# Attention over 200 items: tiles of 32 batches in 12800-byte runs, and a part of the query product on GpSimd

## What was changed

A tile becomes 32 batches times 4 parts of 50 items, so that each partition gets one run of 12800 bytes for keys and one for values, and a tile alone now fills the 1.6 MB that a pair filled. A round is 4 such tiles, still 128 batches. The mask is loaded on 128 partitions, one batch each: the first round's alone, those of the other 15 rounds in one transfer. It is scaled and biased while it is cast, and VectorE reads it from PSUM. ScalarE copies the query to SBUF, and GpSimd multiplies the first 12 items of each partition by it while VectorE multiplies the other 38; VectorE sums all 50. The small loads at the start move from SyncE's queue to ScalarE's, and the wait for the stored output moves to just before the next one is written.

```diff
-    PARTS = 8
+    PARTS = 4
     TB = P // PARTS
     LI = L // PARTS
-    ROW = LI * D
-    HT, ST, RT = 2, 4, 8
-    HALVES = RT // HT
+    RT, ST, GR = 4, 2, 2
     ROUNDS = B // (TB * RT)
     LEAD = 3
+    PI = 12
...
-    keys_v = keys.rearrange("b (o i) d -> (b o) (i d)", o=PARTS).rearrange(
-        "(c t p) x -> c p t x", p=P, t=HT)
-    values_v = values.rearrange("b (o i) d -> (b o) (i d)", o=PARTS).rearrange(
-        "(c t p) x -> c p t x", p=P, t=HT)
-    RUN_PARTS = 8
-    RUN = RUN_PARTS * LI
-    MP = P // RUN_PARTS
-    mask_v = mask.rearrange("(r t m) (q x) -> r (m q) t x", t=RT, m=TB, x=RUN)
+    assert COLS * TB == P and RT * TB == P and RT * LI <= 512 and ROUNDS * P == B
+    keys_v = keys.rearrange("b (o i) d -> (b o) (i d)", o=PARTS).rearrange("(c p) x -> c p x", p=P)
+    values_v = values.rearrange("b (o i) d -> (b o) (i d)", o=PARTS).rearrange("(c p) x -> c p x", p=P)
+    mask_v = mask.rearrange("(r b) x -> b r x", b=P)
...
-        mask_raw = sb("mask_raw", [MP, RT, RUN], int32)
-        mask_f = sb("mask_f", [MP, RT, RUN])
-        place = sb("place", [MP, RUN_PARTS, P])
-        mask_bias = sb("mask_bias", [P, 2, ST * LI])
...
-            def load_mask(r, first):
-                if not first:
-                    sp.wait_ge(mask_cast, r)
-                sp.dma_start(mask_raw[:, :, :], mask_v[r]).then_inc(mask_in, 16)
+                if not first:
+                    sp.wait_ge(summed, RT * (r - 1) + j + 1)
+                sp.dma_start(key_sb[j][:, :, :].rearrange("p i d -> p (i d)"),
+                             keys_v[RT * r + j]).then_inc(keys_in[j], 16)
...
+            sp.dma_start(mask_raw[:, 0, :], mask_v[:, 0, :]).then_inc(mask_in, 16)
             load_keys(0, 1, True)
             sp.dma_start(target_sb[:, HEAD:, :], target_rest).then_inc(target_rest_in, 16)
             sp.dma_start(wv_sb[:, :], w_value).then_inc(wv_in, 16)
-            for j in range(2, LEAD):
-                load_keys(0, j, True)
-            load_mask(1, False)
+            load_keys(0, 2, True)
+            sp.dma_start(mask_raw[:, 1:, :], mask_v[:, 1:, :]).then_inc(mask_rest_in, 16)
...
+            def multiply(r, j):
+                k, h = j // ST, j % ST
+                pool.wait_ge(keys_in[j], 16 * (r + 1))
+                if h == 0:
+                    pool.wait_ge(query_copied, GR * r + k + 1)
+                nc.gpsimd.tensor_tensor(
+                    key_sb[j][:, 0:PI, :], key_sb[j][:, 0:PI, :],
+                    query_sb[:, k, h * D:(h + 1) * D].unsqueeze(1).to_broadcast([P, PI, D]),
+                    ALU.mult).then_inc(first_multiplied, 1)
+            def spread_weights(r, j, first):
+                k, h = j // ST, j % ST
+                pool.wait_ge(exps_ready, RT * r + j + 1)
+                if not first:
+                    pool.wait_ge(cross_ready, RT * (r - 1) + j + 1)
+                nc.gpsimd.tensor_tensor(
+                    spread[:, j, :, :], weights[:, k, h, :].unsqueeze(2).to_broadcast([P, LI, TB]),
+                    own[:, :].unsqueeze(1).to_broadcast([P, LI, TB]), ALU.mult).then_inc(spread_ready, 1)
+                if h == ST - 1:
...
+            def body(r, first, left):
+                multiply(r, 2)
+                spread_weights(r, 0, first)
+                multiply(r, 3)
+                spread_weights(r, 1, first)
+                if left:
+                    multiply(r + 1, 0)
+                spread_weights(r, 2, first)
+                if left:
+                    multiply(r + 1, 1)
+                spread_weights(r, 3, first)
+            multiply(0, 0)
+            multiply(0, 1)
...
-                        q = query[k][:, h * HT * D:(h + 1) * HT * D].rearrange("p (t d) -> p t d", t=HT)
-                        nc.vector.tensor_tensor(key_sb[j][:, :, :, :], key_sb[j][:, :, :, :],
-                                                q.unsqueeze(2).to_broadcast([P, HT, LI, D]),
+                            dve.wait_ge(query_copied, step + 1)
+                        q = query[k][:, h * D:(h + 1) * D]
+                        nc.vector.tensor_tensor(key_sb[j][:, PI:, :], key_sb[j][:, PI:, :],
+                                                q.unsqueeze(1).to_broadcast([P, LI - PI, D]),
                                                 ALU.mult).then_inc(multiplied, 1)
-                        dve.wait_ge(multiplied, half + 1)
-                        nc.vector.tensor_reduce(out=dots[:, k, h * HT * LI:(h + 1) * HT * LI],
-                                                in_=key_sb[j][:, :, :, :].rearrange("p t i d -> p (t i) d"),
+                        dve.wait_ge(multiplied, tile + 1)
+                        dve.wait_ge(first_multiplied, tile + 1)
+                        nc.vector.tensor_reduce(out=dots[:, k, h * LI:(h + 1) * LI], in_=key_sb[j][:, :, :],
                                                 axis=AX.X, op=ALU.add).then_inc(summed, 1)
...
                     nc.vector.scalar_tensor_tensor(
                         out=scores[:, k, :, :].rearrange("p t i -> p (t i)"), in0=dots[:, k, :], scalar=SCALE,
-                        in1=mask_bias[:, k, :], op0=ALU.mult, op1=ALU.add).then_inc(masked, 1)
+                        in1=mask_ps[:, k * ST * LI:(k + 1) * ST * LI], op0=ALU.mult,
+                        op1=ALU.add).then_inc(masked, 1)
...
+            def copy_query(r, k, first):
+                act.wait_ge(query_ready, GR * r + k + 1)
+                if not first:
+                    act.wait_ge(first_multiplied, RT * (r - 1) + ST * (k + 1))
+                nc.scalar.copy(query_sb[:, k, :], query[k][:, 0:ST * D]).then_inc(query_copied, 1)
...
+                nc.scalar.activation(mask_f[:, :], raw, ACT.Copy, bias=-MASKED, scale=MASKED).then_inc(mask_cast, 1)
...
-                for x in range(RUN_PARTS):
-                    last = nc.tensor.matmul(mask_ps[:, 0:RT * LI], place[:, x, :],
-                                            mask_f[:, :, x * LI:(x + 1) * LI], start=(x == 0), stop=(x == RUN_PARTS - 1))
+                for t in range(RT):
+                    for x in range(PARTS):
+                        last = nc.tensor.matmul(mask_ps[:, t * LI:(t + 1) * LI], place[:, t, x, :],
+                                                mask_f[:, x * LI:(x + 1) * LI], start=(x == 0),
+                                                stop=(x == PARTS - 1))
...
                 for i in range(LI):
-                    q = i % COLS * TM
-                    last = nc.tensor.matmul(
-                        cross[j % 2][q:q + TM, 0:TD], spread[:, j, i, :, :].rearrange("p t m -> p (t m)"),
-                        value_sb[j][:, :, i * D:(i + 1) * D], start=(i < COLS), stop=(i >= LI - COLS))
+                    q = i % COLS * TB
+                    last = nc.tensor.matmul(cross[j % 2][q:q + TB, 0:D], spread[:, j, i, :],
+                                            value_sb[j][:, i * D:(i + 1) * D], start=(i < COLS),
+                                            stop=(i >= LI - COLS))
                 last.then_inc(cross_ready, 1)
```

More of the change, by code:

```diff
@@ L74, in sem @@
             return ctx.enter_context(nc.semaphore(name))
-        key_sb = [sb(f"key{j}", [P, HT, LI, D]) for j in range(HALVES)]
-        value_sb = [sb(f"value{j}", [P, HT, LI * D]) for j in range(HALVES)]
-        mask_raw = sb("mask_raw", [MP, RT, RUN], int32)
-        mask_f = sb("mask_f", [MP, RT, RUN])
-        place = sb("place", [MP, RUN_PARTS, P])
-        mask_bias = sb("mask_bias", [P, 2, ST * LI])
[L83 to L91, removed]
+        key_sb = [sb(f"key{j}", [P, LI, D]) for j in range(RT)]
+        value_sb = [sb(f"value{j}", [P, LI * D]) for j in range(RT)]
+        mask_raw = sb("mask_raw", [P, ROUNDS, L], int32)
+        mask_f = sb("mask_f", [P, L])
+        place = sb("place", [P, RT, PARTS, P])
+        query_sb = sb("query_sb", [P, GR, ST * D])
+        dots = sb("dots", [P, GR, ST * LI])
+        scores = sb("scores", [P, GR, ST, LI])
+        peak = sb("peak", [P, GR, SQ])
+        peak_t = sb("peak_t", [P, GR, SQ])
+        batch_peak = sb("batch_peak", [P, GR, SQ // PARTS])
+        shift = sb("shift", [P, GR, SQ])
+        weights = sb("weights", [P, GR, ST, LI])
+        weight_sum = sb("weight_sum", [P, GR, ST])
+        spread = sb("spread", [P, RT, LI, TB])
         sum_spread = sb("sum_spread", [P, RT, TB])
         recip = sb("recip", [P, 1])
-        crossed = sb("crossed", [P, 2, TD])
+        crossed = sb("crossed", [P, 2, D])
         mixed = sb("mixed", [D, P])
@@ L107, in target_attention @@
         ones = sb("ones", [P, 1])
-        fold = sb("fold", [P, TM])
+        fold = sb("fold", [P, TB])
         query = [ps("query0"), ps("query1")]
@@ L114, in target_attention @@
         mask_ps = ps("mask_ps")
[L117 to L120, removed]
+        keys_in = [sem(f"keys_in{j}") for j in range(RT)]
+        values_in = [sem(f"values_in{j}") for j in range(RT)]
+        mask_in, mask_rest_in, weights_in, wv_in, target_in, target_rest_in = (
```

(148 more changed lines are left out.)

35 lines of the change are left out of this document (10 added, 25 removed).

## What the kernel has to compute

```python
B, L, D = 2048, 200, 64          # float32; mask is int32, 0 or 1
q = target_key @ W_target.T
k = einsum('bld,ed->ble', item_keys, W_item)
v = einsum('bld,ed->ble', item_values, W_value)
scores = einsum('bd,bld->bl', q, k) / sqrt(D)
scores = scores + -1e8 * (1.0 - mask)
w = softmax(scores, axis=1)
out = einsum('bl,bld->bd', w, v)
```

## Baseline

| | before |
|---|---|
| time, median of 3 runs | 540.27 us (538.75 to 543.47) |
| time of the profiled execution | 543.49 us |
| its span in the trace | 541.3 us |
| VectorE busy | 481.8 us (89%) |
| TensorE matmul busy | 359.3 us (66%) |
| TensorE weight load busy | 311.4 us (58%) |
| ScalarE busy | 118.0 us (22%) |
| GpSimd busy | 108.4 us (20%) |
| DMA queue of SyncE, share of 16 engines | 98.4% |
| moved | 212.61 MB, mean 393 GB/s |
| SyncE waiting to reload a key buffer until VectorE has summed it | 183.6 us |
| mean granted TensorE clock | 0.656 |

### Profiler output for the unedited kernel

One profiled execution on the slowest core, in us unless ns is written; L12 is line 12 of the kernel. 1 busy time (PEld: TensorE's weight loads), 2 busy tenths in 40 slices (PEclk: granted clock), 3 DMA queues, 4 the chain that ended last, 5 costly groups with the idle time before them and its releaser, 6 DMA issues.

```text
span 541.3 us, 10449 instructions
## 1 busy us (share of the span) xinstructions
PE 359.3 (66%) x4051; PEld 311.4 (58%) x4051; DVE 481.8 (89%) x308; ACT 118.0 (22%) x439; POOL 108.4 (20%) x104
## 2 busy tenths in 40 slices
PE   1849576684858586684856929668386673946755
PEld 1638475674747575564745728556365563845644
DVE  0999999999999999998998989989898898888990
ACT  3411213022222203122111221212221131111202
POOL 1022203022222203122220221302222021220212
PEclk9999657576756556555656675665575576576759
DMA  8999999999999999999999999999999999999991
GB/s 308 393 417 394 416 417 381 419 383 419 396 407 418 385 417 382 417 418 380 417 381 419 416 386 419 386 419 395 408 418 386 418 387 417 416 386 417 416 400 37
DMA packets 39962, 212.61 MB, mean 393 GB/s; under 512 B 4880, under 2 KB 7056, under 8 KB 39952
## 3 DMA queue, kind: packets, MB, share of 16 engines
q1 hardware_dynamic: 37648, 211.94, 98.4%
q10 hardware_dynamic: 2304, 0.53, 0.5%
HBM read 211.93 MB, written 0.52 MB: 392 GB/s over the span
## 4 chain that ended last, share of the span: by engine, by line
DVE 47%; DMA 20%; issue 18%; SPq 6%; PE 4%; POOL 2%; ACT 1%; DVEq 0%; POOLq 0%; ACTq 0%
DVE key L252 25%; DVE dots L256 19%; DMA key<-in_r_item_keys 14%; DMA value<-in_r_item_values 5%; SPq L174 2%; POOL spread L210 2%; SPq L164 2%; PE cross L452 2%; SPq L158 1%; DMA wi_sb<-in_L_rec_W_item 1%; PE mask_ps L419 1%; DVE scores L265 1%; DVE peak L269 1%; DVE peak_t L272 1%; PE query L400 1%
## 5 line engine op out<-in xcount | busy, mean ns | idle before, releaser
L452 PE MATMUL cross<-value,spread 128*32 128x128 f32 x3200 | 184.7, 393 | 133.5 <-issue 67.9
L252 DVE TENSOR_TENSOR key<-key,query 128x3200 f32<-128x3200 f32 x64 | 222.5, 3477 | 36.2 <-DMA key<-in_r_item_keys 20.8
L452 PEld LDWEIGHTS cross<-value,spread 128*32 128x32 f32 x3200 | 153.1, 160 | 144.5 <-issue 126.3
L256 DVE TENSOR_REDUCE dots<-key 128x50 f32<-128x3200 f32 x64 | 223.1, 3486 | 2.2
L210 POOL TENSOR_TENSOR spread<-weights,own 128x800 f32<-128x800 f32 x64 | 97.7, 1548 | 423.3 <-ACT weights L343 423.3
L419 PE MATMUL mask_ps<-mask_f,place 16*128 16x200 f32 x256 | 78.8, 483 | 0.0
L419 PEld LDWEIGHTS mask_ps<-mask_f,place 16*128 16x128 f32 x256 | 70.0, 283 | 2.2
L400 PE MATMUL query<-w_query,target_rep 64*128 64x64 f32 x256 | 51.2, 363 | 26.9 <-DVE key L252 22.8
L400 PEld LDWEIGHTS query<-w_query,target_rep 64*128 64x128 f32 x256 | 46.1, 268 | 37.9 <-issue 19.3
L366 ACT COPY crossed<-cross 128x128 f32<-128x128 f32 x64 | 16.9, 264 | 227.4 <-PE cross L452 227.3
L343 ACT ACTIVATE weights<-scores,shift 128x25 f32<-128x25 f32 x128 | 38.8, 305 | 56.7 <-DVE shift L278 56.6
(11 more groups left out here) (30 smaller groups left out, 69.1 us busy)
## 6 DMA issues: line engine op xcount, KB each, us to landing
key<-in_r_item_keys SPq DMA_DIRECT2D x64, 1600.0 KB, 23.9
value<-in_r_item_values SPq DMA_DIRECT2D x64, 1600.0 KB, 26.1
mask_raw<-in_r_mask SPq DMA_DIRECT2D x16, 100.0 KB, 24.1
out<-out_sb ACTq DMA_DIRECT2D x16, 32.0 KB, 7.1
target_sb<-in_r_target_key SPq DMA_DIRECT2D x1, 384.0 KB, 9.8
target_sb<-in_r_target_key SPq DMA_DIRECT2D x1, 128.0 KB, 7.2
wt_sb<-in_L_rec_W_target SPq DMA_DIRECT2D x1, 16.0 KB, 6.5
wi_sb<-in_L_rec_W_item SPq DMA_DIRECT2D x1, 16.0 KB, 6.6
```

What stands on the lines that cost most here:

```text
L252: nc.vector.tensor_tensor(key_sb[j][:, :, :, :], key_sb[j][:, :, :, :], q.unsqueeze(2).to_broadcast([P, HT, LI, D]), ALU.mult).then_inc(mu ...
L256: nc.vector.tensor_reduce(out=dots[:, k, h * HT * LI:(h + 1) * HT * LI], in_=key_sb[j][:, :, :, :].rearrange("p t i d -> p (t i) d"), axis ...
L452: last = nc.tensor.matmul(cross[j % 2][q:q + TM, 0:TD], spread[:, j, i, :, :].rearrange("p t m -> p (t m)"), value_sb[j][:, :, i * D:(i + ...
```

## On the chip

The kernel now needs 4.7% less time.

| | before | after |
|---|---|---|
| median of 4 runs | 540.88 us (538.75 to 543.47) | 515.34 us (514.78 to 516.66) |
| ratio, 95% interval | | 0.9529 (0.9482 to 0.9576) |
| profiled execution, span | 541.3 us | 513.9 us |
| VectorE busy | 481.8 us | 432.5 us |
| GpSimd busy | 108.4 us | 311.2 us |

What follows compares the result with a forecast made beforehand. The prediction took the DMA transfers to bound the kernel. From 540 us it took 11 for the mask and 3 for longer runs, added 4 for the tail and took 1 for VectorE's last tile: 529 us, range 519 to 540.

Steps and rivals of the forecast that it cites:

- The transfers bound the kernel before, and VectorE idles behind them: Per tile of the kernel before: keys and values take 7.8 us to transfer, VectorE needs about 7.6 us.
- the 0.84 us per tile that GpSimd takes over lies off the path: VectorE's product: GpSimd takes 12/50 of 3.48 us, 54 us in all, becoming VectorE idle time except in the last tile.
- Loading the mask on 128 partitions gains 11 us: Mask loads: dips lose 20 us over 16 rounds; runs spread over 128 partitions cost 4 to 12 us; 11 us gained.
- Longer runs give 3 us: Key and value loads: half as many packets may give up to 9 us; 3 us counted.
- The end grows by 4 us: Kernel's tail: two GpSimd spreads before the last two crosses add 3.1 us, the crosses perhaps more; about 4 us longer.
- the last tile of VectorE gives back 1: Last tile: GpSimd's share of the product shortens VectorE's work there, 1 us gained.
- Two spreads: Tail: two GpSimd spreads stand before the last two crosses, each 3.1 us instead of 1.55, adding 3.1 us.
- The last crosses: Tail: each goes from 25 to 50 matmuls of half the width; its 1.7 us grows by perhaps 1 us, twice.
- GpSimd's spread and product fit beside each other: GpSimd per tile: 3.1 us of spread and 1.5 us of multiply make 4.6 of 7.8 us, which fits.

## Looking back

### Why the kernel became 25 us faster, and where the prediction went wrong

**The main cause.** The mask of a round was loaded onto 16 partitions, and each time the rate of all transfers broke down, from some 420 to 90 GB/s in the worst half microsecond looked at, and took some 5 us to recover. With 14 of the 16 loads left out, the kernel before fell from 539.7 to 522.1 us. With as many such loads added to the kernel after, which has its mask on 128 partitions, it rose from 515.3 to 536.1 us; added on 128 partitions instead, to 520.2. These last two loads also differ in the order in which they read the mask's rows; the kernel after, whose own mask rows are read even further apart, moves them at 340 GB/s onto 128 partitions, so the order is not likely to be the cause, though no run shows it alone.

**The rest.** Some 7 to 8 us more come from two parts that need each other, because two limits lie almost on one another once the dips are gone. VectorE with the whole product needs 7.67 us per tile and works from 14 us to 505 us without waiting for a key; the transfers need 7.78 us per tile at 421 GB/s (6400-byte runs), 7.67 at 427 (12800-byte runs), and deliver from about 2 us on. With VectorE doing the whole product the kernel after took 522.9 us; with 6400-byte runs but GpSimd's help it took 522.6 us; with both parts, 515.3 us. In these three traces the last shift, VectorE's last instruction before the final exponentials, ends at 504.7, 504.8 and 498.1 us; in the kernel before without 14 mask loads, which has neither part, at 505.5.

**The forecast was 529 us, range 519 to 540; 515.3 lies below it.** Two steps made the miss: the gain of the mask was put at 11 us where some 18 came, and longer runs and GpSimd's help together at 3 us where 7 to 8 came. Step by step:

- *The transfers bound the kernel before, and VectorE idles behind them.* Right. GpSimd's part of the product put alone into the kernel before left it at 541.2 us, ratio 1.003; VectorE's waits for keys grew from 20.8 to 60.6 us. (It also waited 10.5 us for GpSimd there.)
- *So the 0.84 us per tile that GpSimd takes over lies off the path after the change too, and I counted nothing for it.* This step failed. It judged the new kernel by the limit of the old one, where the dips of the mask held VectorE up as well. My own figures for the time between dips, 7.6 us per tile of VectorE against 7.8 of transfers, left 0.2 us per tile of room, 13 us over 64 tiles, and VectorE starts its first product only at 14 us, 12 us after the loads begin to deliver. By these figures the two are already tied once the dips are gone. The real 7.67 us of VectorE and 7.67 of transfers left no room at all. Taking GpSimd's help out of the kernel after costs 8 us.
- *Loading the mask on 128 partitions gains 11 us (20 lost in dips, 4 to 12 for the new loads).* Right in mechanism, but this term was sized too small, and it is the larger part of the miss: 14 loads fewer gave 17.6 us, and that was cut off at VectorE's own work. Added to the kernel after, a load costs 1.55 us on 16 partitions and 0.43 on 128, a difference of 1.1 us, 18 us over 16 rounds. My 11 left some 9 us for the new loads; as the kernel after makes them, nearly all in one transfer at 340 GB/s, they take some 4.5.
- *Longer runs give 3 us.* Too small: the steady rate rose from 421 to 427 GB/s, and 6400-byte runs in the kernel after cost 7 to 8 us. This is the same gain as that of GpSimd's help, not a second one, as each needs the other. The trace of the kernel before could not show this, as it has one length of run only for keys and values.
- *The end grows by 4 us, and the last tile of VectorE gives back 1.* The sum is about right, the end from the last shift on going from 12.8 to 15.8 us, but one term was right by luck. Two spreads took 5.72 us instead of 3.05, 2.7 more where I had 3.1. The last crosses took 2.30 and 2.47 us instead of 1.7, and I had put 1 us on each because there are twice as many matmuls. It was the granted TensorE clock, 0.68 and 0.67 there against 1.00 in the kernel before: at 1.00 such a cross took 1.65 us (in the kernel after with the extra mask loads on partitions 0 to 15). The kernel before without 14 mask loads, whose crosses are the old ones, also took 14.6 us from the last shift to the end.
- *GpSimd's spread and product fit beside each other.* Right, though the product took 1.82 us where I had 1.5, and the spread 2.88 where I had 3.1. VectorE never waits for GpSimd in the kernel after.

In sum, in the profiled executions: up to VectorE's last shift the kernel before lost 23 us to waits (514.0 us for 491 us of work). The mask gives these back. Longer runs and GpSimd's help together carry the shift 7 us further, and the end takes 3 us. With 18 us for the mask and 8 for the other two, the forecast's own sum would have been 540 - 18 - 8 + 4 - 1 = 517 us.

The Trainium skill, "DMA: Bandwidth & Descriptors", section "Where 436 GB/s comes from", puts the limit into SBUF at 435.2 GB/s. The trace's steady 427 GB/s lies 2% under it, so by that figure little is left to gain from the transfers. The same section says that from HBM to SBUF the HBM side, about 358 GB/s, is the limit; the 427 GB/s measured here with one core at work decide against that.

### What to carry to other kernels

When a change touches two engines that are nearly tied, work out both limits for the kernel as it will be, not only as it is: work that is off the path today is on it as soon as the other limit moves. Look at the transfer rate in fine slices, because a full DMA share can hide a dip: in the 40 slices of the kernel before the share stands at nine tenths or more while the rate falls from 417 to 381 GB/s. A small transfer that lands on a few partitions in the middle of a stream can cost many times its bytes, here 1.55 us of the stream for 0.24 us worth of data; load such data once, spread over all partitions.

### What the runs showed of the hardware that I had not expected

- 100 KB in 800-byte runs cost 1.55 us of the stream on partitions 0 to 15, 1.10 us on every eighth partition, and 0.43 us on all 128, each to about 0.3 us; at 427 GB/s they would be 0.24 us. The Trainium skill, "SBUF — State Buffer", section "Door 1: The DMA port swizzle", says that four neighbouring partitions share one of 16 ways in. By its formula partitions 0 to 15 reach 4 of them, every eighth partition 8, and all partitions 16. As an estimate from that page and the measured 427 GB/s for all 16, the load alone would take 0.96, 0.48 and 0.24 us. The first step down agrees within the error (0.45 us measured, 0.48 by the page); the second does not (0.67 against 0.24), so something else costs too in the loads onto 16 partitions. What it is stays open; the order in which they read the mask's rows differs as well.
- Runs of 12800 bytes moved at 427 GB/s and runs of 6400 at 421, in kernels that are otherwise alike but for a gap of 64 bytes between the two halves in SBUF.
- A cross of 50 matmuls with 64 columns took no longer than one of 25 with 128 columns, at the same granted clock of 1.00: 1.65 us against 1.69. At 0.54 it took 2.85 us.
- GpSimd's product of 128x768 took 1.82 us (2.37 ns per element of a partition), its spread of 128x1600 only 2.88 us (1.80 ns). VectorE's product took 1.10 ns beside a busy GpSimd and 1.09 in the kernel before, so GpSimd at work did not slow VectorE here; VectorE's second operand lies in PSUM.
